# Two attention layers with expert stages: order of the setup, loops, score banks and row maxima

## The chip, the cores and the metric

The kernel runs on one core of a Trainium2 chip. The metric is the device time of one execution in microseconds (us); all times without a unit here are microseconds. The engines are TensorE (PE, with its weight loads shown as PEld), VectorE (DVE), ScalarE (ACT), GpSimd (POOL) and SyncE (SP, which issues most transfers). They work through queues of their own and wait for each other by semaphores.

## What is computed

The input has 16 elements of 512 tokens with 128 features. Each goes through two layers of attention (16 heads of width 8) and experts:

```python
    x = L0_attn_x
    xn = _layernorm(x, axis=-1)
    x = x + _L0_attn_ref(xn, ...) + _L0_ffn_ref(xn, ...)
    xn = _layernorm(x, axis=-1)
    x = x + _L1_attn_ref(xn, ..., L1_attn_rel_emb) + _L1_ffn_ref(xn, ...)
    return x
```

`_L0_attn_ref` is attention within a window of 32 keys ("win"); `_L0_ffn_ref` is causal latent attention ("mla") and 8 experts, the two best for each token. `_L1_attn_ref` is attention over all 512 keys with a table of relative positions ("rel"):

```python
        rel = rel_emb[idx]
        qk = jnp.einsum('bhld,bhrd->bhlr', q, k) / np.sqrt(HEAD_DIM)
        qk = qk + jnp.einsum('bhld,lrd->bhlr', q, rel)
        att = jax.nn.softmax(qk, axis=-1)
```

`_L1_ffn_ref` chooses the two of 8 experts with the greatest distance to their centroids.

## The kernel before

Five programs stand side by side, one for each engine. Stages follow each other: a setup, layer 0 over the 16 elements, the experts of layer 0 over blocks of 512 rows, layer 1 over the 16 elements, its experts, and the sum of the results.

**Setup.** SP issues, in order, the loads of the relative table (L399, L400), 27 loads of weights and biases (L403, among them two of the centroids into hn and h2), the zero rows, three stores of the relative table's parts (L408), twelve loads that build rel_stack (L412), and only then x of element 0 (L475 by L447). DVE clears two pairs of stacks (q_stack, k_stack, L984 to L986) and other tiles, splits the relative table into three parts (L995 to L1000), makes constants from the loads, clears q_parts (L1021), where the relative table's parts lay, and waits for itself at L1022; the norm of element 0 (first_norm_a to first_norm_d, L1285) follows. PE (L1499 to L1501) and ACT (L782, L783) wait for all of the setup before their first work on element 0. From the norm on there is one chain: transposes of xn (project_xn) and of the scaled hn (project_h), projections, a split of q and k into three bfloat16 parts on POOL (split_parts), twelve stores to scratch (store_parts) and the loads of the stacks (load_stacks), from which PE takes its first scores (L1576).

**Loops.** In both layers the first and the last element are written out. The elements between them run in a loop of the engines (Fori: 14 passes in layer 0, and in layer 1 seven passes of two elements). A pass ends with a branch of each engine; semaphore waits inside are made against registers.

**A tile of layer 1.** The 512 queries of an element are cut into 32 tiles (NS) of 16 queries, for all heads and keys. A tile's scores fill two PSUM banks, in four blocks by key tile: scores(t, 0) to scores(t, 3), each 8 matmuls with k (L1875) and 8 with the relative table (L1879). The names of the steps: max_tile (DVE, the big maximum over key tiles and banks, mcol, L1379); transpose_tile_max (PE, two transposes, L1888); then max_row on DVE with the small maximum (cm, L1383), PE's transpose of that (transpose_row_max, L1894), and the split of the row in two bfloat16 parts (crow, L1389 and L1391); shift (PE, 8 matmuls that subtract the row's maximum from the scores in PSUM, L1901); the exponentials (ACT, one instruction per tile, L920). Eight tiles make a quarter; its sum over the keys (sum_quarter, 128 matmuls, L1910) runs in the second tile of the next quarter, then copy_quarter, normalise_quarter and add_quarter on DVE and small transposes and a projection on PE. DVE's other work for the next element (combine, norms, distances, picks) is spread over set tiles, and so are PE's projections (T_XN to T_RANK, L378).

Three pairs of banks go round. tile_bank (L387) turns their order from one element to the next, so that the last tiles of one element and the first of the next share banks; there, shift(t - 2) comes ahead of the scores (L1919), and the wait for the exponentials (L1870) is for one tile later. The order in a tile is written out: on PE scores 0 and 1, shift of t - 2, scores 2, transpose_tile_max of t - 1, scores 3, transpose_row_max of t - 1, then the quarter's work; on DVE max_row of t - 1, max_tile of t, then the rest.

## Time and profile before

| | us |
|---|---|
| median of 3 runs (lowest, highest) | 5015.34 (5011.96, 5028.63) |
| profiled execution | 5013.16 |
| its span, first to last instruction | 5011.3 |
| PE busy | 3768.8 (75%) |
| DVE busy | 2636.5 (53%) |
| ACT busy | 1350.5 (27%) |
| POOL busy | 1298.3 (26%) |

A busy share is a mean over stages with different limits, and the PE's matmuls are pipelined, so a busy PE is not a PE at its peak. In the rows below, a number in square brackets behind an instruction is the idle time of its engine before it, and the name there is what ended that time. "issue" is time in which the engine waited for nothing that the profile shows. The granted clock of PE is given as a share of 2.4 GHz.

### The profile page before, as it was taken

To read this page: it belongs to the slowest core of one execution; us is meant where nothing else is said; L and a number is where in the kernel's file an instruction comes from. 1 tells how busy PE (TensorE), PEld (TensorE's weight loads), DVE (VectorE), ACT (ScalarE), POOL (GpSimd) and SP (SyncE) were. 2 spreads that over 40 slices of the span, in tenths; PEclk is the share of its full clock that TensorE was granted. 3 is DMA by queue.
4 is the path that set the end of the run, shared out by engine and by line. 5 is a ranking of instruction groups with operands and counts; after the bars stand their busy time and mean duration, and the time that the engine had idled before them with its cause. 6 is when DMAs were issued, how large, how long until landed. Compare 5 with 4: busy or idle time off the path is not lost.

```text
span 5011.3 us, 148164 instructions
## 1 busy us (share of the span) xinstructions
PE 3768.8 (75%) x64161; PEld 3022.3 (60%) x64161; DVE 2636.5 (53%) x6136; ACT 1350.5 (27%) x1909; POOL 1298.3 (26%) x1400
## 2 busy tenths in 40 slices
PE   1777777777777776857888888888888888889960
PEld 0555455545455554546777777777877777776630
DVE  5555554555555554225566566666666665663322
ACT  0333323332323332322222222222222222223310
POOL 2222222222222222442221222112221222102237
PEclk9898989898999988978998999999999989999985
DMA  2233333333333321533223333332223333303433
GB/s 45 59 71 67 66 66 67 65 70 67 61 63 61 61 59 41 158 113 75 50 53 66 66 66 61 62 62 60 49 47 59 66 66 63 61 20 121 129 107 101
DMA packets 262165, 347.07 MB, mean 69 GB/s; under 512 B 51832, under 2 KB 225880, under 8 KB 256864
## 3 DMA queue, kind: packets, MB, share of 16 engines
q1 hardware_dynamic: 223968, 250.64, 25.0%
q0 software_dynamic: 31424, 85.75, 5.6%
q8 instruction: 546, 8.95, 0.8%
q10 hardware_dynamic: 6144, 1.06, 0.1%
q14 instruction: 83, 0.68, 0.0%
HBM read 185.35 MB, written 150.91 MB: 67 GB/s over the span
## 4 chain that ended last, share of the span: by engine, by line
PE 50%; DVE 23%; issue 15%; DMA 5%; POOL 3%; ACT 3%; ACTq 1%; SPq 1%; DVEq 0%; POOLq 0%
PE ps L1910 5%; PE ps L1879 5%; DVE cm L1383 4%; DVE mcol L1379 4%; PE ps L1875 4%; PE ps L1901 3%; PE ps L1888 3%; PE ps L1894 3%; PE ps L1816 3%; DMA q_stack<-cpart 2%; POOL probs L773 2%; PE ps L1619 2%; PE ps L1576 2%; DVE negmax L1256 2%; PE ps L1999 2%
## 5 line engine op out<-in xcount | busy, mean ns | idle before, releaser
L920 ACT ACTIVATE probs<-ps 128x1024 f32<-128x1024 f32 x512 | 524.7, 1025 | 1565.8 <-PE ps L1901 1554.3
L1879 PE MATMUL ps<-q_stack,rel_stack 128*128 128x32 bf16 x16384 | 829.6, 193 | 67.2 <-issue 67.2
L1879 PEld LDWEIGHTS ps<-q_stack,rel_stack 128*128 128x128 bf16 x16384 | 629.7, 101 | 68.3 <-issue 68.3
L1379 DVE TENSOR_REDUCE mcol<-ps 128x256 f32<-128x1024 f32 x512 | 627.0, 1225 | 62.1 <-PE ps L1879 40.0
L1208 DVE TENSOR_REDUCE negmax<-ps 128x1 f32<-128x384 f32 (+6 forms) x528 | 415.1, 801 | 270.9 <-PE ps L1578 267.1
L1576 PE MATMUL ps<-k_stack,q_stack 128*128 128x128 bf16 (+3 forms) x1024 | 307.2, 358 | 187.2 <-DVE negmax L1208 114.2
L1383 DVE TENSOR_REDUCE cm<-ps 128x2 f32<-128x256 f32 x512 | 216.8, 424 | 418.1 <-PE ps L1888 416.5
L1875 PE MATMUL ps<-k_stack,probs 128*128 128x32 bf16 x8192 | 370.0, 178 | 56.6 <-DMA k_stack<-scr_rel_q 40.1
L832 ACT ACTIVATE probs<-ps 128x512 f32<-128x512 f32 (+2 forms) x512 | 339.1, 701 | 252.7 <-PE ps L1621 250.8
L1875 PE MATMUL ps<-k_stack,o_raw_win 128*128 128x32 bf16 x8192 | 371.4, 178 | 47.5 <-issue 38.6
L1875 PEld LDWEIGHTS ps<-k_stack,probs 128*128 128x128 bf16 x8192 | 333.2, 98 | 81.2 <-issue 64.6
L1875 PEld LDWEIGHTS ps<-k_stack,o_raw_win 128*128 128x128 bf16 x8192 | 332.9, 98 | 74.2 <-issue 55.8
L1901 PE MATMUL ps<-crow,sel_c 128*128 128x128 bf16 x4096 | 336.7, 229 | 30.0 <-issue 22.3
L1619 PE MATMUL ps<-q_stack,k_stack 128*128 128x512 bf16 (+3 forms) x1024 | 264.1, 319 | 93.0 <-DMA q_stack<-cpart 77.4
L1910 PE MATMUL ps<-probs,v 128*16 128x128 f32 x8192 | 261.6, 289 | 36.0 <-issue 34.8
L1576 PEld LDWEIGHTS ps<-k_stack,q_stack 128*128 128x128 bf16 x1024 | 123.1, 121 | 266.1 <-DVE negmax L1208 140.7
L1901 PEld LDWEIGHTS ps<-crow,sel_c 128*128 128x128 bf16 x4096 | 255.8, 102 | 33.1 <-issue 24.4
L1910 PEld LDWEIGHTS ps<-probs,v 128*16 128x16 f32 x8192 | 231.3, 103 | 55.8 <-issue 39.7
L1888 PE MATMUL ps<-ident,mcol 128*128 128x128 f32 x1024 | 232.1, 311 | 22.4 <-DVE mcol L1379 15.7
L1578 PE MATMUL ps<-causal_qk,identb 128*128 128x128 bf16 x1024 | 245.4, 262 | 0.0
L1389 DVE CAST crow<-ps 2x128 bf16<-2x128 f32 x512 | 142.5, 278 | 192.7 <-PE ps L1894 192.7
L1894 PE MATMUL ps<-ident,cm 128*2 128x128 f32 x512 | 144.0, 281 | 108.9 <-DVE cm L1383 78.0
(309 smaller groups left out, 7014.9 us busy)
## 6 DMA issues: line engine op xcount, KB each, us to landing
yd<-probs SPq DMA_DIRECT2D x78, 256.0 KB, 2.2
scr_mla_q<-q_plain SPq DMA_DIRECT2D x96, 128.0 KB, 2.4
scr_mla_k<-k_parts SPq DMA_DIRECT2D x96, 128.0 KB, 2.4
q_stack<-scr_mla_q SPq DMA_DIRECT2D x16, 768.0 KB
k_stack<-scr_mla_k SPq DMA_DIRECT2D x16, 768.0 KB
scr_win_q<-q_plain SPq DMA_DIRECT2D x96, 128.0 KB, 2.4
scr_win_k<-k_parts SPq DMA_DIRECT2D x96, 128.0 KB, 2.4
q_stack<-scr_win_q SPq DMA_DIRECT2D x16, 768.0 KB
```

The costliest lines, as they stand in the source:

```text
L832: nc.scalar.activation(probs[:, o:o + width], PS[:, bank:bank + n, :].rearrange("p b c -> p (b c)")[:, 0:width], ACT.Exp).then_inc(s_ex["m ...
L920: nc.scalar.activation(pr[:, :, :, l:l + LB], PS[:, b:b + 2, :].rearrange("p b (k h l) -> p (b k) h l", k=2, h=H), ACT.Exp).then_inc(s_ex[ ...
L1208: v.tensor_reduce(negmax[:, h0 // HT, h0 % HT:h0 % HT + nh, j], src, AX.X, ALU.max, negate=True).then_inc(s_mx["mla"], 1)
L1379: v.tensor_reduce(mcol[:, t % 2], src, AX.X, ALU.max).then_inc(s_rm, 1)
L1383: v.tensor_reduce(cm[:], PS[:, 6, 0:2 * P].rearrange("p (c k) -> p c k", c=2), AX.X, ALU.max, negate=True).then_inc(s_rc, 1)
L1576: mm(PS[:, bank + r // per, c:c + keys], q0[:, h, j * P:j * P + P], k0[:, h, 0:keys], start=(r % per == 0), stop=True, skip_group_check=True)
L1619: mm(PS[:, bank, c:c + w], k0[:, h, kt * P:kt * P + P], q0[:, h, kt * P:T], start=(c == 0), stop=True, skip_group_check=True)
L1875: mm(out[:, h:h + 2, :], kp[:, h // 2, kt * P:kt * P + P], qp[:, h:h + 2, l0:l0 + LB], start=(kt % 2 == 0 and h == 0), stop=True, skip_gro ...
L1879: last = mm(out[:, :, 2 * u:2 * u + 2], rel_stack[:, c:c + P], qe[:, :, l0 + 2 * u:l0 + 2 * u + 2], start=False, stop=True, skip_group_che ...
L1888: last = nc.tensor.transpose(PS[:, 6, c * P:c * P + P], mcol[:, t % 2, c * P:c * P + P], ident[:])
L1901: last = mm(PS[:, bank + k // 2, (k % 2) * 2 * P + c * P:(k % 2) * 2 * P + c * P + P], sel_c[:, c, :], crow[:], start=False, stop=True, sk ...
L1910: last = mm(PS[32 * r:32 * r + VW, 7, n * P:n * P + P], vs[par][:, kt, 4 * n + r, :], pr[:, kt, 4 * n + r, :], start=(n == 0 and kt == 0), ...
```

## The change

Setup: SP loads x first, then the weights, then the relative table; the centroids go to o_raw["mla"]. The stores and loads of the relative table come behind the first stack loads (rel_table). DVE clears what the first matmuls need, runs the norm of element 0, waits for the loads, and clears the first pair of stacks, makes the constants, splits the relative table and clears the second pair; the part of k_stack that holds ones is written as 32-bit words. The waits of the other engines are split to match. q_parts is cleared at the end of layer 0.

Loops: each Fori is a Python range, so every pass is written out, on all five engines, and waits are made against constants.

Layer 1: the banks go round over all tiles of all elements. DVE takes the big maximum of tile t first, then the row split (split_row, cut out of max_row) of tile t - 1, then the small maximum of tile t. PE's transpose_tile_max waits for that split; shift comes behind it, ahead of scores 3; the quarter's sum comes a tile later, between scores 0 and 1. ACT takes the exponentials of each bank by themselves, and PE signals and waits by bank.

```diff
-            (hn[:].rearrange("p a b -> p (a b)"),
+            (o_raw["mla"][:, 0, :],
              dram["L1_ffn_centroid"].rearrange("(o e) d -> o (e d)", o=1)[:, 0:4 * D].to_broadcast([P, 4 * D])),
-            (h2[:].rearrange("p a b -> p (a b)"),
+            (o_raw["mla"][:, 1, :],
              dram["L1_ffn_centroid"].rearrange("(o e) d -> o (e d)", o=1)[:, 4 * D:8 * D].to_broadcast([P, 4 * D])),
...
-        def tile_bank(par, t):
-            if t < 0:
-                par, t = 1 - par, t + NS
-            return 2 * ((t if par == 0 else -t) % 3)
+        def tile_bank(g):
+            return 2 * (g % 3)
...
-            sp.dma_start(relx[:, 0:256], rel_t[:, tail:NREL]).then_inc(s_relx, 16)
-            sp.dma_start(relx[:, 256:256 + NREL], rel_t).then_inc(s_relx, 16)
+            load_x(0)
             with nc.allow_non_contiguous_dma(reason="one row repeated, and short biases"):
                 for dst, src in loads:
                     sp.dma_start(dst, src).then_inc(s_load, 16)
+            sp.dma_start(relx[:, 0:256], rel_t[:, tail:NREL]).then_inc(s_relx, 16)
+            sp.dma_start(relx[:, 256:256 + NREL], rel_t).then_inc(s_relx, 16)
             sp.wait_ge(s_vset, 1)
             sp.dma_start(zrow_d.rearrange("a (b c) -> (a b) c", c=P), zero_b[:]).then_inc(s_rel_ld, 16)
-            sp.wait_ge(s_vset, 2)
-            for p in range(3):
-                sp.dma_start(rel_d[p], relp[:, p, :]).then_inc(s_rel_sp, 16)
...
-            sp.wait_ge(s_load, NLOAD)
-            sp.wait_ge(s_vset, 3)
-            sp.wait_ge(s_rel_ld, 208)
+            sp.wait_ge(s_rel_ld, 16)
+
+            def rel_table():
+                sp.wait_ge(s_vset, 4)
...
-            load_x(0)
             store_parts(0, "mla")
+            sp.wait_ge(s_vset, 3)
             load_stacks(0, "mla", 0)
+            rel_table()
+            sp.wait_ge(s_vset, 5)
             first_layer(0, True, False)
-            with sp.Fori(1, B - 1) as i:
+            for i in range(1, B - 1):
                 first_layer(i, False, False)
...
-            with sp.Fori(0, B // 2 - 1) as u:
+            for u in range(B // 2 - 1):
                 second_layer(u * 2 + 1, 1, False)
                 second_layer(u * 2 + 2, 0, False)
...
+            pool.wait_ge(s_load, NLOAD)
             keep_x(0)
...
+            pool.wait_ge(s_vset, 6)
             prep(0, 0)
...
             act.wait_ge(s_load, NLOAD)
-            act.wait_ge(s_vset, 3)
...
+            act.wait_ge(s_vset, 2)
             first_layer(0, True, False)
...
-                    act.wait_ge(s_rsh, i * NS + t + 1)
-                    b = tile_bank(par, t)
+                    b = tile_bank(i * NS + t)
                     l = t % NSQ * LB
-                    nc.scalar.activation(pr[:, :, :, l:l + LB],
-                                         PS[:, b:b + 2, :].rearrange("p b (k h l) -> p (b k) h l", k=2, h=H),
-                                         ACT.Exp).then_inc(s_ex["rel"], 1)
+                    for n in range(2):
+                        act.wait_ge(s_rsh, 2 * (i * NS + t) + n + 1)
+                        nc.scalar.activation(pr[:, 2 * n:2 * n + 2, :, l:l + LB],
+                                             PS[:, b + n, :].rearrange("p (k h l) -> p k h l", k=2, h=H),
+                                             ACT.Exp).then_inc(s_ex["rel"], 1)
...
+            v.memset(PS[:, 6:8, :], 0.0).then_inc(s_vset, 1)
...
+            def clear_stacks(n):
+                v.memset(q_stack[n][:], 0.0)
+                v.memset(k_stack[n][0:96], 0.0)
+                return v.memset(k_stack[n][96:P].bitcast(I32), ONES)
+
             first_norm_a(0)
             first_norm_b(0)
             first_norm_c(0)
             first_norm_d(0)
+            dve.wait_ge(s_const, NCONST)
+            dve.wait_ge(s_load, NLOAD)
+            v.tensor_copy(identb[:], ident[:])
+            v.tensor_scalar_mul(bk0s[:], col["L0_attn_bk"][:], SCALE)
+            v.tensor_scalar_mul(bk1s[:], col["L1_attn_bk"][:], SCALE).then_inc(s_vset, 1)
+            dve.wait_ge(s_vset, 2)
+            clear_stacks(0).then_inc(s_vset, 1)
+            dve.wait_ge(s_vset, 3)
...
+            dve.wait_ge(s_relx, 32)
...
+            clear_stacks(1).then_inc(s_vset, 1)
+            dve.wait_ge(s_vset, 5)
             first_layer(0, True, False)
...
+            dve.wait_ge(s_rel_sp, 48)
+            v.memset(q_parts[:], 0.0).then_inc(s_vset, 1)
             plan(0)
...
                     v.tensor_reduce(cm[:], PS[:, 6, 0:2 * P].rearrange("p (c k) -> p c k", c=2), AX.X, ALU.max,
                                     negate=True).then_inc(s_rc, 1)
+
+                def split_row(t):
                     dve.wait_ge(s_rct, tile(t) + 1)
                     src = PS[0:2, 6, 2 * P:3 * P]
                     if t >= 1 or not first:
-                        dve.wait_ge(s_rsh, tile(t))
+                        dve.wait_ge(s_rsh, 2 * tile(t))
...
                 for t in range(NS):
+                    max_tile(t)
                     if t >= 1 or not first:
-                        max_row(t - 1)
-                    max_tile(t)
+                        split_row(t - 1)
...
+                    if old and t % NSQ == 1:
+                        copy_quarter(e, n)
+                    max_row(t)
+                    if old:
                         if t % NSQ == 2:
                             normalise_quarter(e, "rel", n)
...
-            pe.wait_ge(s_vset, 2)
+            pe.wait_ge(s_vset, 1)
             mm(PS[:, 0, 0:1], before[:], ones_b[:, 0:1], start=True, stop=True).then_inc(s_pcol, 1)
             pe.wait_ge(s_load, NLOAD)
-            pe.wait_ge(s_vset, 3)
-            pe.wait_ge(s_rel_ld, 208)
...
             project_mla_k(0)
+            pe.wait_ge(s_vset, 4)
             first_layer(0, True, False)
...
-                    if kt == 0 and (t >= 3 or not first):
-                        pe.wait_ge(s_ex["rel"], tile(t) - (2 if t >= 1 else 1))
+                    if kt % 2 == 0 and tile(t) >= 3:
+                        pe.wait_ge(s_ex["rel"], 2 * (tile(t) - 3) + kt // 2 + 1)
...
                 def transpose_tile_max(t):
+                    if tile(t) >= 1:
+                        pe.wait_ge(s_rcs, tile(t))
                     pe.wait_ge(s_rm, tile(t) + 1)
...
-                    last.then_inc(s_rsh, 1)
+                        if k % 2 == 1:
+                            last.then_inc(s_rsh, 1)
...
                 for t in range(NS):
-                    if t == 0 and not first:
-                        shift(t - 2)
                     scores(t, 0)
+                    q = (t - 1) // NSQ - 1
+                    if t % NSQ == 2 and (q >= 0 or not first):
...
+                        if q >= 0:
+                            sum_quarter(i, par, q)
+                        else:
+                            sum_quarter(i - 1, 1 - par, NT - 1)
                     scores(t, 1)
-                    if t >= 2 or (t == 1 and not first):
-                        shift(t - 2)
                     scores(t, 2)
                     if t >= 1 or not first:
                         transpose_tile_max(t - 1)
+                    if t >= 2 or not first:
+                        shift(t - 2)
                     scores(t, 3)
                     if t >= 1 or not first:
                         transpose_row_max(t - 1)
...
                 if final:
+                    transpose_tile_max(NS - 1)
                     shift(NS - 2)
-                    transpose_tile_max(NS - 1)
                     transpose_row_max(NS - 1)
...
             pe.wait_ge(s_yc, NB)
+            pe.wait_ge(s_rel_ld, 208)
             prep_xn(0)
```

## Rows read from the trace of the kernel before

**Rows 1.** The page: the span, and the chain's shares by engine.
```profile
span 5011.3 us, 148164 instructions
...
PE 50%; DVE 23%; issue 15%; DMA 5%; POOL 3%; ACT 3%; ACTq 1%; SPq 1%; DVEq 0%; POOLq 0%
```

**Rows 2.** Timeline of the start: start, duration, engine, line, operation [idle before].
```profile
13.97 0.91 SPq L403 DMA_DIRECT2D c_L_ffn_g<-in_L_ffn_g  x2
...
48.62 1.34 DVE L1021 MEMSET q_parts<- 128x1537 uint32 x1 [0.39 <-DVE zq L1019]
...
58.80 1.09 PE L1505 MATMUL ps<-ident,xn 128*128 128x128 f32 x4 [14.11 <-DVE xn L1045]
...
61.29 0.60 ACT L780 ACTIVATE xn_t<-ps 128x512 f32<-128x512 f32 x1
...
64.43 1.11 PE L1505 MATMUL ps<-ident,hn 128*128 128x128 f32 x4 [4.54 <-DVE hn L1040]
...
106.94 0.29 PE L1576 MATMUL ps<-k_stack,q_stack 128*128 128x128 bf16 x1 [33.14 <-DMA k_stack<-scr_mla_k]
```

**Rows 3.** Chain of waits at an element border of layer 0: start, duration.
```profile
451.08 2.69 issue
```

**Rows 4.** Timeline of one plain tile of layer 1, element 3.
```profile
2723.12 1.22 DVE L1379 TENSOR_REDUCE mcol<-ps 128x256 f32<-128x1024 f32 x1
2723.15 0.46 PEld L1901 LDWEIGHTS ps<-crow,sel_c 128*128 128x128 bf16 x8
...
2724.39 0.20 PEld L1888 LDWEIGHTS ps<-ident,mcol 128*128 128x128 f32 x2 [0.28 <-DVE mcol L1379]
...
2724.87 0.42 DVE L1383 TENSOR_REDUCE cm<-ps 128x2 f32<-128x256 f32 x1 [0.53 <-PE ps L1888]
2724.87 0.40 PE L1879 MATMUL ps<-q_stack,rel_stack 128*128 128x32 bf16 x8
...
2725.97 0.28 DVE L1391 TENSOR_TENSOR crow<-ps,crow 2x128 bf16<-2x128 f32 x1
...
2726.28 1.22 DVE L1379 TENSOR_REDUCE mcol<-ps 128x256 f32<-128x1024 f32 x1
```

**Rows 5.** Transfers issued up to 110: size, median time from issue to landing.
```profile
c_L_ffn_g<-in_L_ffn_g SPq DMA_DIRECT2D x2, 0.5 KB, 4.3
```

**Rows 6.** Line L1263, once per element: elements 0 and 1, then 1 to 14.
```profile
L1263 DVE TENSOR_TENSOR yg<-ps,yg x2: 681/681/681, 183.2 to 296.7; 128x512 f32<-128x512 f32 x2
...
L1263 DVE TENSOR_TENSOR yg<-ps,yg x14: 679/680/681, 296.7 to 1840.5; 128x512 f32<-128x512 f32 x14
```

**Rows 7.** Timeline at a border of layer 1 with a branch (elements 2, 3).
```profile
2691.27 1.22 DVE L1379 TENSOR_REDUCE mcol<-ps 128x256 f32<-128x1024 f32 x1
...
2694.52 0.77 PEld L1901 LDWEIGHTS ps<-crow,sel_c 128*128 128x128 bf16 x8 [4.11 <-issue]
...
2700.60 1.23 DVE L1379 TENSOR_REDUCE mcol<-ps 128x256 f32<-128x1024 f32 x1 [0.25 <-issue]
```

**Rows 8.** Timeline at a border of layer 1 without a branch (elements 3, 4).
```profile
2834.56 1.22 DVE L1379 TENSOR_REDUCE mcol<-ps 128x256 f32<-128x1024 f32 x1
...
2839.72 1.23 DVE L1379 TENSOR_REDUCE mcol<-ps 128x256 f32<-128x1024 f32 x1
```

**Rows 9.** Chain of waits in element 0 of layer 1: start, duration.
```profile
2384.49 8.64 issue
```

**Rows 10.** Timeline: big maxima around the quarter's sum and the normalising tile, element 1.
```profile
2427.71 1.22 DVE L1379 TENSOR_REDUCE mcol<-ps 128x256 f32<-128x1024 f32 x1
...
2434.26 1.22 DVE L1379 TENSOR_REDUCE mcol<-ps 128x256 f32<-128x1024 f32 x1
...
2437.55 1.22 DVE L1379 TENSOR_REDUCE mcol<-ps 128x256 f32<-128x1024 f32 x1
```

**Rows 11.** Windows: length, PE, PEld, DVE, ACT, POOL busy, granted clock, DMA, GB/s.
```profile
2720.00:2730.00 10.00, 9.31 (x241) 8.53 (x237) 7.12 (x13) 3.07 (x3) 0.00 (x0) 1.00 0.13 36
2394.00:2397.00 3.00, 2.93 (x49) 2.76 (x47) 0.57 (x2) 1.02 (x1) 0.00 (x0) 0.50 1.00 118
```

More of the change, by code:

```diff
@@ L720, in _ @@
             first_layer(0, True, False)
-            with pool.Fori(1, B - 1) as i:
+            for i in range(1, B - 1):
                 first_layer(i, False, False)
@@ L941, in _ @@
             second_layer(0, 0, True, False)
-            with act.Fori(0, B // 2 - 1) as u:
+            for u in range(B // 2 - 1):
                 second_layer(u * 2 + 1, 1, False, False)
@@ L1456, in _ @@
             second_layer(0, 0, True, False)
-            with dve.Fori(0, B // 2 - 1) as u:
+            for u in range(B // 2 - 1):
                 second_layer(u * 2 + 1, 1, False, False)
@@ L1987, in _ @@
             second_layer(0, 0, True, False)
-            with pe.Fori(0, B // 2 - 1) as u:
+            for u in range(B // 2 - 1):
                 second_layer(u * 2 + 1, 1, False, False)
```

126 lines of the change are left out of this document (55 added, 71 removed).

## The prediction

> **What bounds the kernel now.** I read the chain of waits first [rows 1]. It lies on TensorE (PE) for half of the span and on VectorE (DVE) for a quarter, and 15% is "issue", time in which an engine waits for nothing that the profile shows. No engine is full, so every gain here is a wait that goes. The question is which stage has waits that this change touches. The timeline answers for the start [rows 2]: the first matmul of layer 0 starts at 106.94. The chain at an element border of layer 0 shows 2.69 of issue between two matmul groups [rows 3], where PE's loop branches back. In layer 1 the timeline shows one tile repeating [rows 4]: from one big maximum (mcol) to the next 3.16, and every step waits for the one before it. Maximum, two transposes (tile transpose), small maximum (cm), transpose of cm (row transpose), the two row operations on crow, next maximum: DVE and PE take turns, so this loop is DVE-and-PE latency, not work. PE waits twice in it, before the tile transpose and before the row transpose.
>
> The profiled execution took 5013.16, its span 5011.3 [rows 1]; 1.9 lies around the span, and the median of the runs, 5015.34, is 2.2 higher.
>
> **Setup.** All loads now stand behind x alone, the relative table behind them, and the norm of element 0 runs before the stacks are cleared. Before, the last loads were issued at 13.97 + 0.91 [rows 2] and land 4.3 later [rows 5], so about 19; two table loads leave the queue ahead of them and x enters it, which nearly cancels. PE, ScalarE (ACT) and Pool wait for those loads, so the first transposes go from 58.80 to about 19. Before, the second transposes waited for hn from DVE at 64.43, but xn_t began 2.5 after the first transposes and took 0.60 [rows 2]; hn is now ready early (x lands long before 19), so they start 3.1 after, at 22. From there to the first layer-0 matmul is an unchanged chain of projections, Pool's split, twelve stores and the stack loads: 106.94 - 64.43 = 42.5. That makes 64.5, a gain of 42.4. What could end later: DVE's clearing and constants. The whole old setup on DVE ended at 49.96 [rows 2]; less than half of it is needed for the first stacks, and begun at 19 it is done before the stores near 41; the rest, with the relative table, fits before 64. The three stores and twelve loads of the relative table now sit on SP's queue behind the first stack loads and share the transfer engines with them; SP's next store and load wait behind them, needed only later. I take 1 off for it (0 to 4): **-41.5**. If the cover failed, the whole old setup, 50 long, would have to pass on DVE behind the loads, and the first matmul would come at 69. The memset of q_parts moves to the end of layer 0, ahead of the block plan that starts the expert stage: **+1.4** [rows 2]. The int32 form of the ones halves a memset that is now hidden, and the new o_raw square and sum replaces two of each: 0.
>
> **Loops written out.** Nothing changes in what is executed except the branches and the arithmetic on registers. The register operations cost nothing I can find: element 0 of layer 1 is already written out and its plain tiles take as long as those inside the loop. The branches cost. In layer 0 there are 13 taken branches. The lower bound of one is the 2.69 of issue [rows 3]. The upper bound is from the one line that runs once per element [rows 6]: 113.5 over the border without a branch (elements 0 to 1), (1840.5 - 296.7)/13 = 118.75 over the others, so 5.2. I take 4.0 since part of the 5.2 is the first element's different transfers: 13 x 4.0 = **-52** (-35 to -68). In layer 1 six branches: the border tile with a branch is 2700.60 - 2691.27 = 9.33 [rows 7], without one 2839.72 - 2834.56 = 5.16 [rows 8]; chain to chain the wait itself is 4.11. I take 3.8 each, nearer to this row than to the 2.69 of layer 0: **-23** (-16 to -25).
>
> What the trace shows of fetching speaks against more: in layer 1 PE also stands for 8.64 in mid-tile with no branch near [rows 9], once or twice in each element, while the next element's stacks are loaded. The row shown is from element 0, which is written out before the change too, so this stays. The Trainium skill, "Runtime: NRT & Kernel Launch", section "Instruction fetch mechanics", says that prefetch is sequential and a taken branch forces a fetch, and that fetching in a straight line is mostly hidden. The first half agrees with 2.69 and 4.11, the second not with 8.64. By its second half these stalls would be the loops' and go with them (rival E).
>
> **Banks round over all elements.** Before, the bank order turned at each border, so the old tile's shift and its exponential had to end before the new element's first scores. The border tile takes 5.16 against 3.16 [rows 4, 8]. After, a border is an ordinary tile of 3.26 (below): 15 x 1.9 = **-28**.
>
> **Big maximum ahead of the row.** The new loop, by the waits in the diff: maximum of t; then on DVE the row split of t-1; PE's tile transpose of t now waits for that split; behind it on PE stand the shift of t-1 and the last quarter of the scores of t+1; these release the maximum of t+1. Durations [rows 4]: maximum 1.22 + 0.03; two row operations at 0.31; 0.05 to PE; tile transpose and one score block to its last matmul 2725.27 - 2724.39 = 0.88; the shift between them 0.44; 0.03 back. Sum 3.26 against 3.16. So the plain tile does not get shorter: the wait for the row's round trip goes, and the shift and a score block, which ran beside DVE before, come onto the loop in its place. PE's own work in a tile is about 2.6, so it waits 0.65 once instead of twice a little. I count, per element of 32 tiles:
> - 15 plain tiles, +0.10 each: +1.5.
> - About 11 tiles that carry other DVE work. It now stands behind the small maximum, which ends 1.25 + 0.62 + 0.05 + 0.48 + 0.42 = 2.82 into the tile. A normalising tile (0.60 of work) comes to 3.44, before 2437.55 - 2434.26 = 3.29 [rows 10]: +0.15 each, +1.65.
> - Four tiles with the sum over a quarter. Before 6.55 [rows 10], 3.39 over the plain tile, all of it added. Now it stands between the first and second score blocks and fills PE's wait: 2.6 + 3.4 + 0.25 for the last exponentials = 6.25: -0.3 each, -1.2.
> - A projection on PE fits in the one longer wait, about -0.2.
> Together +1.8 x 16 = **+29** (-0.25 to +0.25 a tile over some 430 tiles is the real uncertainty, so -40 to +90).
>
> **Exponentials by bank.** Two of 128x512 take about 0.60 each (the nearest row is ACT's copy of that size [rows 2]) instead of one of twice the size. ACT is idle most of a tile. PE's next scores wait for a bank's exponentials of three tiles back; the half shift releases the first, which ends about 1.0 after the shift began; PE wants the bank after 0.44 + 0.44 + 0.11 = 0.99. A wait of 0.1 at most falls into PE's 0.65: 0. If that cover were gone it would be 0.1 x 512 = 51.
>
> **The sum.** -41.5 + 1.4 - 52 - 23 - 28 + 29 = -114. 5011.3 - 114 + 1.9 = **4899**, or about 4901 against the median.
>
> **Rivals.**
> A, slower: the clock falls in the tiles. In the plain stretch the granted clock is 1.00, the 2.4 GHz level, with two short waits of PE per tile; it falls to 0.50, 1.2 GHz, behind the long stalls [rows 11]. PE's waits now come in one piece of 0.65. If this lets the clock fall, the new loop suffers more than the old, as the shift is on it: 8 shift loads take 0.77 at the low level against 0.46 [rows 4, 7], with the transposes and scores about 4.0 a tile. On all 430 tiles +300, 5200; it ends slower than before once about 160 tiles, 38%, run low. Against it: the waits of 0.2 to 0.3 before do not do it. Chance 0.06. The Trainium skill, "TensorE: Matmul & The Clock Gate", section "A second HAM failure mode: psum-queue depth-cycling", tells of a kernel that went round PSUM banks with short idle times and whose clock moved between the two levels; by that rule this rival holds, and the steady 1.00 so far disagrees.
> B, about the same: written-out code has to be fetched by every engine in layer 0 too, and one stall like the 8.64 [rows 9] falls on the chain in each of 13 elements: +112, 5011. Against it: layer 0 issues its instructions far more slowly than layer 1. Chance 0.05.
> C, faster: the row split does not hold the tile transpose, and the loop closes on PE's work, about 2.7 a plain tile: 0.5 x 15 x 16 = 120 to 150 more, 4765. It needs the split to end before the maximum of the next tile, which DVE's order forbids. Chance 0.06.
> D, the early start is eaten: the relative table's transfers hold the stacks and SP's queue, the first matmul comes near 85 and layer 0 keeps 2.7 a border: 4940. Chance 0.09.
> E, faster: the stalls inside the tiles of layer 1 go with the loops: 8.64 [rows 9] in each of 16 elements, 138 more, 4761. Against it is the row itself, in code without a loop. Chance 0.04.
>
> **How the numbers follow.** Forecast 0.70, A 0.06, B 0.05, C 0.06, D 0.09, E 0.04. The forecast's own range, from the bounds of layer 0 (+-17), the tiles (-70 to +60, less at 8 in 10) and the setup, is 4840 to 4960; D lies in it, A, B, C and E outside. Range 4830 to 4968. About 0.3% (15) is what a measurement of this kernel can tell from no change: faster by more 0.90 (the forecast, C, D, E and the 0.01 of A that stays short of the point where it costs all), within 0.05 (B), slower 0.05 (the rest of A).
>
> **What would show it.** First layer-0 matmul near 65; no issue gap at the borders of either layer and one border of layer 0 some 114 from the next; a border tile of layer 1 equal to a plain one; a plain tile of 3.2 to 3.3 with one wait of PE before the tile transpose released by crow; tiles with the sum near 6.25; the stalls of 8 still there. The prediction is wrong if plain tiles come below 3.0 or above 3.5, or if the granted clock falls in them.

## The result and the profile after

The changed kernel takes 4840.24 (4835.45 to 4848.68); the kernel before, timed beside it, has a median of 5018.56. The ratio of the two is 0.9645, 95% interval 0.9623 to 0.9667. The forecast was 4899 in a range of 4830 to 4968: the direction and the range hold, but the gain is 178 in place of 114. The profiled execution took 4835.45, its span is 4833.6, 177.7 less than [rows 1]. First the page: span and the chain's shares by engine.

```profile
span 4833.6 us, 143068 instructions
...
PE 52%; DVE 20%; issue 13%; DMA 5%; ACT 5%; POOL 3%; SPq 1%; ACTq 1%; POOLq 0%; DVEq 0%
```

The chain still lies on PE and DVE; the share of "issue" went from 15% to 13%. Where the time went is read from markers that both traces have, with the line that runs once per element of layer 0 (L1263 before, L1227 now) and the first and last big maximum of layer 1:

| stretch | predicted | measured (profiled executions) |
|---|---|---|
| start to the marker of element 0 | -41.5 | 183.2 to 141.4: -41.8 |
| marker of element 0 to that of element 15, layer 0 | -52 | 1766.7 to 1731.1: -35.6 |
| from there to the first maximum of layer 1 (memset, experts) | +1.4 | 337.6 to 341.6: +4.0 |
| first to last maximum of layer 1 | -22 (-23, -28, +29) | 2213.3 to 2106.3: -107.0 |
| behind it | 0 | +2.7 |
| sum | -114 | -177.7 |

The timeline of the kernel after, same columns as [rows 2] and [rows 4]: the start, a plain tile of layer 1, its tenth tile (the second one with a sum), and a border between elements.

```profile
18.49 1.11 PE L1515 MATMUL ps<-ident,xn 128*128 128x128 f32 x4 [9.63 <-DMA c_L_ffn_g<-in_L_ffn_g]
...
21.73 1.09 PE L1515 MATMUL ps<-ident,hn 128*128 128x128 f32 x4 [2.12 <-ACT xn_t L783]
...
65.13 0.27 PE L1586 MATMUL ps<-k_stack,q_stack 128*128 128x128 bf16 x1 [34.06 <-DMA k_stack<-scr_mla_k]
...
2628.84 1.22 DVE L1387 TENSOR_REDUCE mcol<-ps 128x256 f32<-128x1024 f32 x1 [0.46 <-PE ps L1890]
...
2629.99 0.27 DVE L1399 CAST crow<-ps 2x128 bf16<-2x128 f32 x1
2630.29 0.28 DVE L1401 TENSOR_TENSOR crow<-ps,crow 2x128 bf16<-2x128 f32 x1
2630.62 0.20 PEld L1901 LDWEIGHTS ps<-ident,mcol 128*128 128x128 f32 x2 [0.40 <-DVE crow L1401]
...
2630.79 0.54 PEld L1914 LDWEIGHTS ps<-crow,sel_c 128*128 128x128 bf16 x8
...
2631.29 0.31 PEld L1886 LDWEIGHTS ps<-k_stack,o_raw_win 128*128 128x128 bf16 x8
...
2631.99 1.22 DVE L1387 TENSOR_REDUCE mcol<-ps 128x256 f32<-128x1024 f32 x1 [0.47 <-PE ps L1890]
...
2639.95 1.22 DVE L1387 TENSOR_REDUCE mcol<-ps 128x256 f32<-128x1024 f32 x1
...
2642.56 0.69 DVE L1405 COPY o_raw_mla<-ps 128x512 f32<-128x512 f32 x1 [0.90 <-PE ps L1924]
2643.78 0.42 DVE L1391 TENSOR_REDUCE cm<-ps 128x2 f32<-128x256 f32 x1 [0.53 <-PE ps L1901]
2644.12 0.86 DVE L990 BATCH_NORM_STATS2 stats<-res 128x6 f32<-128x128 f32 x4
...
2645.51 1.23 DVE L1387 TENSOR_REDUCE mcol<-ps 128x256 f32<-128x1024 f32 x1
...
2736.42 1.22 DVE L1387 TENSOR_REDUCE mcol<-ps 128x256 f32<-128x1024 f32 x1 [0.46 <-PE ps L1890]
2739.57 1.22 DVE L1387 TENSOR_REDUCE mcol<-ps 128x256 f32<-128x1024 f32 x1 [0.47 <-PE ps L1890]
```

The start is as forecast: first transposes at 18.49, second at 21.73, first matmul of layer 0 at 65.13. A plain tile is 2631.99 - 2628.84 = 3.15, and PE waits once in it, for crow, where the prediction put the wait (0.40 long; the prediction had 0.65); the tenth tile is 5.56; the border tile is 3.15, a plain one. The marker of layer 0 (elements 0 and 1, then 1 to 14), beside [rows 6]:

```profile
L1227 DVE TENSOR_TENSOR yg<-ps,yg x2: 680/680/680, 141.4 to 257.5; 128x512 f32<-128x512 f32 x2
...
L1227 DVE TENSOR_TENSOR yg<-ps,yg x14: 678/680/681, 257.5 to 1763.3; 128x512 f32<-128x512 f32 x14
```

An element of layer 0 takes (1763.3 - 257.5)/13 = 115.8 in place of 118.75; but elements 0 to 1 take 116.1, more than the 113.5 of before.

Two pieces of the chain of waits of the kernel after, in element 3 of layer 1 (start, duration):

```profile
2705.22 8.83 issue
...
2720.78 2.27 issue
```

The windows of the kernel after, same columns as [rows 11], of a plain stretch and around the first of these pieces:

```profile
2627.00:2639.00 12.00, 10.88 (x283) 9.81 (x283) 8.31 (x20) 4.34 (x8) 0.00 (x0) 1.00 0.11 32
2708.70:2718.70 10.00, 4.65 (x85) 4.53 (x86) 2.11 (x4) 1.08 (x2) 0.00 (x0) 0.50 1.04 135
```

The stalls of [rows 9] are still there, in code without any loop. The granted clock is 1.00 in the plain tiles and 0.50 behind a stall, as before.

### The profile page after: what moved, and what is told of

It reads as the page before. It is cut to its first block, busy times and chain, and to the rows that moved or that the text cites. A ratio compares the mean times of both kernels' runs of the same rounds, so it can differ in the third digit from the quotient of the medians.

```text
span 4833.6 us, 143068 instructions
## 1 busy us (share of the span) xinstructions
PE 3689.7 (76%) x64161; PEld 2977.7 (62%) x64161; DVE 2576.2 (53%) x6134; ACT 1381.9 (29%) x2421; POOL 1298.3 (27%) x1400
## 4 chain that ended last, share of the span: by engine, by line
PE 52%; DVE 20%; issue 13%; DMA 5%; ACT 5%; POOL 3%; SPq 1%; ACTq 1%; POOLq 0%; DVEq 0%
PE ps L1890 6%; PE ps L1924 5%; PE ps L1886 5%; DVE negmax L1172 5%; PE ps L1901 4%; PE ps L1914 4%; PE ps L1827 3%; DVE negmax L1220 3%; DMA q_stack<-cpart 3%; POOL probs L776 2%; ACT probs L834 2%; PE ps L1629 2%; PE ps L2016 2%; PE ps L2017 2%; PE ps L1586 2%
## 5 line engine op out<-in xcount | busy, mean ns | idle before, releaser
L924 ACT ACTIVATE probs<-ps 128x512 f32<-128x512 f32 x1024 | 555.9, 595 | 1517.3 <-PE ps L1914 1512.4
L1586 PE MATMUL ps<-k_stack,q_stack 128*128 128x128 bf16 (+3 forms) x1024 | 284.1, 337 | 149.2 <-DVE negmax L1172 112.9
L1886 PEld LDWEIGHTS ps<-k_stack,probs 128*128 128x128 bf16 x8192 | 307.8, 98 | 97.8 <-issue 83.7
L1886 PEld LDWEIGHTS ps<-k_stack,o_raw_win 128*128 128x128 bf16 x8192 | 307.2, 98 | 48.4 <-issue 33.4
L1914 PEld LDWEIGHTS ps<-crow,sel_c 128*128 128x128 bf16 x4096 | 288.2, 102 | 14.9 <-issue 6.0
L1629 PEld LDWEIGHTS ps<-q_stack,k_stack 128*128 128x128 bf16 x1024 | 107.6, 105 | 198.5 <-issue 64.1
L1588 PE MATMUL ps<-causal_qk,identb 128*128 128x128 bf16 x1024 | 224.6, 246 | 0.0
L1024 DVE COPY o_raw_mla<-ps 128x512 f32<-128x512 f32 x64 | 44.2, 691 | 325.0 <-PE ps L1647 325.0
```

The source lines that it names most:

```text
L924: nc.scalar.activation(pr[:, 2 * n:2 * n + 2, :, l:l + LB], PS[:, b + n, :].rearrange("p (k h l) -> p k h l", k=2, h=H), ACT.Exp).then_inc ...
L1586: mm(PS[:, bank + r // per, c:c + keys], q0[:, h, j * P:j * P + P], k0[:, h, 0:keys], start=(r % per == 0), stop=True, skip_group_check=True)
L1588: last = mm(PS[:, bank + r // per, c + keys - P:c + keys], identb[:], causal_qk[:], start=False, stop=True, skip_group_check=True)
L1629: mm(PS[:, bank, c:c + w], k0[:, h, kt * P:kt * P + P], q0[:, h, kt * P:T], start=(c == 0), stop=True, skip_group_check=True)
L1886: mm(out[:, h:h + 2, :], kp[:, h // 2, kt * P:kt * P + P], qp[:, h:h + 2, l0:l0 + LB], start=(kt % 2 == 0 and h == 0), stop=True, skip_gro ...
L1914: last = mm(PS[:, bank + k // 2, (k % 2) * 2 * P + c * P:(k % 2) * 2 * P + c * P + P], sel_c[:, c, :], crow[:], start=False, stop=True, sk ...
```

## The experiments

Ratios are to the kernel before; the changed kernel has 0.9645. The medians come from several sessions, in which the kernel before had 5017.56 to 5023.88, so a difference of two medians of different sessions is uncertain by a few us.

| kernel | median | ratio, 95% interval |
|---|---|---|
| old order and sum's old place | 4888.3 | 0.9738 (0.9722 to 0.9754) |
| sum's old place | 4857.24 | 0.9676 (0.9661 to 0.9691) |
| banks turn at borders | 4876.75 | 0.9713 (0.9695 to 0.9732) |
| one exponential a tile | 4945.4 | 0.9842 (0.9823 to 0.9861) |
| before, loops written out | 4967.52 | 0.9888 (0.9872 to 0.9904) |
| layer 0 in a loop | 4876.8 | 0.9716 (0.9702 to 0.9729) |
| shift cut in two | 4789.67 | 0.9548 (0.9530 to 0.9566) |
| stack loads one by one | 4778.55 | 0.9525 (0.9502 to 0.9547) |
| both of these | 4753.72 | 0.9466 (0.9447 to 0.9485) |
| both, loads in four groups | 4735.89 | 0.9423 (0.9402 to 0.9444) |
| both, loads in three pairs | 4778.01 | 0.9516 (0.9503 to 0.9529) |

**The order of the maxima, undone.** On DVE max_row and split_row of t-1 stand ahead of max_tile again; PE's tile transpose no longer waits for the split, and the quarter's sum is back in its old place. The shift moves on PE:

```diff
                     scores(t, 1)
+                    if t >= 2 or not first:
+                        shift(t - 2)
                     scores(t, 2)
                     if t >= 1 or not first:
                         transpose_tile_max(t - 1)
-                    if t >= 2 or not first:
-                        shift(t - 2)
                     scores(t, 3)
```

> The changed kernel with the old order inside a tile of layer 1: small maximum and row of tile t-1 before the big maximum of t, shift between the second and third score block, no wait of the tile transpose for the row split, and the quarter's sum back at the end of its tile. Setup, written-out loops, banks in the round and exponentials by bank stay. Theory 1, the step of the prediction (this part costs 29): 4840 - 29 = 4811, plain tile 3.16 against 3.26. Theory 2, read from the two traces tile by tile (outside the border tile this part brought 51: 29 in the tenth tile of an element, 22 in the others): 4840 + 51 = 4891, plain tile 3.17 against 3.15, tenth tile near 7.5 against 5.6, border tile plain in both.

4888.3, 48 above the changed kernel: theory 2. The theory of the prediction, 29 below it, falls. The timeline of its tenth tile:

```profile
2654.87 1.22 DVE L1387 TENSOR_REDUCE mcol<-ps 128x256 f32<-128x1024 f32 x1
2659.24 0.69 DVE L1405 COPY o_raw_mla<-ps 128x512 f32<-128x512 f32 x1 [3.15 <-PE ps L1923]
2659.85 0.86 DVE L990 BATCH_NORM_STATS2 stats<-res 128x6 f32<-128x128 f32 x4
...
2661.34 0.42 DVE L1391 TENSOR_REDUCE cm<-ps 128x2 f32<-128x256 f32 x1
...
2662.76 1.22 DVE L1387 TENSOR_REDUCE mcol<-ps 128x256 f32<-128x1024 f32 x1
```

7.89 against 5.56. Two things make the difference. The first is the clock. PE's side of the same stretch, and the windows of the tenth tile in this element and in element 5 (columns as in [rows 11]):

```profile
2653.83 0.37 PE L1906 MATMUL ps<-ident,cm 128*2 128x128 f32 x1 [1.67 <-DVE cm L1391]
2654.14 5.03 PE L1923 MATMUL ps<-probs,v 128*16 128x128 f32 x128
```

```profile
2654.87:2662.76 7.89, 7.82 (x214) 7.00 (x207) 4.22 (x16) 1.08 (x2) 1.05 (x1) 0.87 0.02 4
2929.11:2935.66 6.55, 6.48 (x203) 6.13 (x195) 4.23 (x16) 1.09 (x2) 1.04 (x1) 1.00 0.01 3
```

In the ninth tile of the old order DVE's work for the next element stands ahead of the small maximum, and PE waits 1.67 for it; then the sum runs in part at the low clock. The three kernels with the old order (before, before with loops written out, this one) have this wait in every element but the last. In 10, 12 and 11 of their 16 elements the granted clock of the tenth tile is below 1.00, and the tile takes 7.69 to 9.36; in all others it is 1.00, and the tile takes 6.55, like the other sum tiles. Why the clock falls behind the same wait in some elements and not in others is not shown. In the changed kernel the ninth tile's longest wait of PE is 0.36, and the tenth tile has 1.00 in every element. The second thing is the order (with the sum's place) at full clock, 6.55 against 5.57. In the old order sum, copy, statistics, small maximum and the row's round trip stand in one line on the way to the next big maximum (small maximum and round trip, 2661.34 to 2662.76, add 1.42 behind the statistics). In the new one the small maximum is ahead of the statistics, and the next maximum can follow these at once.

**The sum's place alone.**

```diff
                     scores(t, 0)
-                    q = (t - 1) // NSQ - 1
-                    if t % NSQ == 2 and (q >= 0 or not first):
...
+                        if t % NSQ == 1:
...
+                            sum_quarter(e, p, n)
```

> The changed kernel with only the sum over a quarter moved back: from between the first and second score blocks of the tile after to the end of its old tile. Theory 1, the step of the prediction (0.3 in each of 64 sums): 4840 + 19 = 4859. Theory 2, the traces' difference in the four tiles with the sum (1.6 + 28.9 + 4.1 + 1.8 = 36) is all the sum's place: 4876, with the tenth tile back near 7.5. Theory 3, the tenth tile's gain comes from the new order on DVE and not from the sum's place: at most 4850, tenth tile stays near 5.6.

4857.24, 17 above: theory 1, the 19 of the prediction. The intervals of the two ratios overlap a little (0.9661 to 0.9691 and 0.9623 to 0.9667), but the trace shows the price where it belongs: the second, tenth and eighteenth tiles together are 20 longer over the 16 elements. The tenth tile is 5.95 (median over the elements), so its gain comes mostly from the order, as theory 3 had it. What remains for the order alone is 4888.3 - 4857.24 = 31 of gain; the prediction had it at a loss of 29 + 19 = 48. In the traces of these two runs the tenth tile is 26 longer in all with the old order, 17 of it where the clock fell.

**Banks that turn at borders.**

```diff
-            return 2 * (g % 3)
+            return 2 * ((t if par == 0 else -t) % 3)
...
+                    if t == 0 and not first:
+                        shift(t - 2)
                     scores(t, 0)
```

> The changed kernel with the old rule of banks: the order turns at each border of an element, and the shift of the last tile but one and its exponentials go ahead of the first scores of the new element. Theory 1, the step of the prediction: the border tile goes from 3.15 to about 5.16, 15 x 1.9 = 28, so 4868. Theory 2, the border waited for something else that the written-out code took away: border tile stays near 3.2, 4840.

4876.75, 37 above. The border tiles are 5.46 to 5.70, 36 longer in all; the tiles where no stall lies stay as they were. One border:

```profile
2738.59 1.23 DVE L1388 TENSOR_REDUCE mcol<-ps 128x256 f32<-128x1024 f32 x1 [0.47 <-PE ps L1891]
2744.29 1.23 DVE L1388 TENSOR_REDUCE mcol<-ps 128x256 f32<-128x1024 f32 x1
```

Theory 1, at 2.4 a border in place of 1.9.

**One exponential per tile.**

```diff
-                    for n in range(2):
-                        act.wait_ge(s_rsh, 2 * (i * NS + t) + n + 1)
+                    act.wait_ge(s_rsh, 2 * (i * NS + t) + 2)
...
-                                             ACT.Exp).then_inc(s_ex["rel"], 1)
+                                         ACT.Exp).then_inc(s_ex["rel"], 2)
```

> The changed kernel with one exponential of 128x1024 per tile, waiting for the whole shift, instead of one per bank. Theory 1: the exponentials stay covered in this form too: 4840, plain tile 3.15. Theory 2: the first score block of the next tile but two waits for them: they end 0.24 + 1.03 = 1.27 behind the shift, PE comes there 0.48 + 0.10 = 0.58 behind it, so PE waits 0.69 of which 0.40 is its slack in a plain tile: 0.29 x some 400 tiles = 116, 4956, plain tile 3.4.

4945.4, 105 above: theory 2. The timeline of a plain tile, now 3.40 (3.39 the one below):

```profile
2647.38 1.02 ACT L923 ACTIVATE probs<-ps 128x1024 f32<-128x1024 f32 x1 [2.37 <-PE ps L1913]
...
2648.45 0.27 PEld L1885 LDWEIGHTS ps<-k_stack,o_raw_win 128*128 128x128 bf16 x8 [0.83 <-ACT probs L923]
```

PE stands for 0.83 ahead of a score block until the exponential ends. By bank the wait is gone. So this edit is no gain by itself (in the old order a plain tile takes 3.17 with either form), but without it the new order is slower than the old one: a plain tile of 3.40 against 3.17.

**Only the loops written out, in the kernel before.**

```diff
-            with pe.Fori(1, B - 1) as i:
+            for i in range(1, B - 1):
...
-            with pe.Fori(0, B // 2 - 1) as u:
+            for u in range(0, B // 2 - 1):
```

> The kernel before with nothing but the loops of both layers written out on all five engines; setup, banks, order of the maxima and exponentials are the old ones. Theory 1, the steps of the prediction: 13 x 4.0 in layer 0 and 6 x 3.8 in layer 1, -75, about 4944 against 5019. Theory 2, read from the two traces: layer 0 gives 13 x 2.74 = 36 and layer 1 22, -58, about 4961; an element of layer 0 takes 116, border tiles of layer 1 all near 5.4. Theory 3, the tenth tile of an element, shorter by 1.8 in the changed kernel, and the stalls in the tiles come from the loops: 30 or more further, below 4930.

4967.52, less by 50 as medians and by 56 as the ratio has it: nearest to theory 2. The last tiles of the elements are together 22.6 shorter (the prediction's 23), the tenth tile stays at 7.9, the stalls stay. Theory 3 falls. The three tiles in which the stalls lie came out 8.8 longer in this trace, so the stretch of layer 1 as a whole is only 13.2 shorter; over the other kernels that leave the loads alone, these tiles differ by about as much.

**Layer 0 back in its loop**, in the changed kernel (the same edit undone there):

> The changed kernel with the loop of layer 0 back on all five engines, layer 1 still written out. Theory 1, the step of the prediction (4.0 a branch): 4840 + 52 = 4892. Theory 2, the trace (2.74 an element): 4840 + 36 = 4876, the elements of layer 0 alternating near 117 and 121 again.

4876.8, 37 above: theory 2. With the loop, here and in the kernel before, PE has 13 issue waits of 2.7 to 3.4 in layer 0, one for each branch; in both kernels without it there is none over 0.9. Its marker row:

```profile
L1227 DVE TENSOR_TENSOR yg<-ps,yg x15: 678/680/680, 141.5 to 1803.4; 128x512 f32<-128x512 f32 x15
```

(1803.4 - 141.5)/14 = 118.7 an element, against 115.9 written out. The even alternation of 117 and 121 that theory 2 expected didn't come: elements 1 to 13 go from 116.7 to 121.4 without order.

**x behind the loads.**

```diff
-            load_x(0)
...
                     sp.dma_start(dst, src).then_inc(s_load, 16)
+            load_x(0)
```

> The changed kernel with the load of x moved behind the other loads of the first queue (still ahead of the relative table); everything else of the new setup stays. Theory 1, x leads because its norm is the first chain: x lands near 17.5 instead of 3.7, the row for xn comes 6 and that for hn 10 behind it, so the first transposes start near 24.5 instead of 18.5 and the second near 28.5 instead of 21.7: the first matmul of layer 0 comes 7 later. Theory 2, the clearing of the stacks and the loads set the start anyway: no change. The whole time can tell 7 hardly; the timeline of the start can.

The timeline of its start:

```profile
23.08 1.08 PE L1515 MATMUL ps<-ident,xn 128*128 128x128 f32 x4 [14.20 <-DVE xn L1009]
...
28.71 1.12 PE L1515 MATMUL ps<-ident,hn 128*128 128x128 f32 x4 [4.54 <-DVE hn L1004]
...
71.90 0.27 PE L1586 MATMUL ps<-k_stack,q_stack 128*128 128x128 bf16 x1 [33.81 <-DMA k_stack<-scr_mla_k]
```

Theory 1: 71.90 - 65.13 = 6.8 later, the second transposes at 28.71 again released by hn. So 7 of the 42 are x's place in the queue. The rest must be what else was taken from ahead of the first stacks; its parts were not tested one by one. The one time of the whole, 4840.06, tells nothing, as expected.

**The shift cut in two.** The loop of the tile says that half of the shift may stand behind the last score block:

```diff
                     if t >= 2 or not first:
-                        shift(t - 2)
+                        shift(t - 2, (0,))
                     scores(t, 3)
+                    if t >= 2 or not first:
+                        shift(t - 2, (1,))
```

> The changed kernel with the shift of a tile cut in two on TensorE: the half for the first bank stays between the tile transpose and the last score block, the half for the second bank goes behind that block, and so off the loop of the maxima. Theory 1, a plain tile is the loop big maximum, row split, tile transpose, shift, last score block: it loses half the shift, 0.25, from 3.15 to 2.90, in some 26 of 32 tiles of 16 elements, about 100: 4740. Theory 2, TensorE's own work bounds the tile: PE waits 0.40 in a plain tile, so this is not reached and the result is the same as of theory 1. Theory 3, the second bank's exponentials, 0.48 later, hold the third score block, or the small maximum and DVE's other work hold the tile: 3.1 or more, 4820 to 4840.

The timeline of a plain tile of it:

```profile
2625.93 1.23 DVE L1387 TENSOR_REDUCE mcol<-ps 128x256 f32<-128x1024 f32 x1 [0.24 <-PE ps L1890]
...
2627.71 0.20 PEld L1901 LDWEIGHTS ps<-ident,mcol 128*128 128x128 f32 x2 [0.18 <-DVE crow L1401]
...
2627.88 0.32 PEld L1914 LDWEIGHTS ps<-crow,sel_c 128*128 128x128 bf16 x4
...
2628.63 0.24 PEld L1914 LDWEIGHTS ps<-crow,sel_c 128*128 128x128 bf16 x4
...
2628.86 1.23 DVE L1387 TENSOR_REDUCE mcol<-ps 128x256 f32<-128x1024 f32 x1 [0.25 <-PE ps L1890]
```

A plain tile is 2.93, as the loop says, so the loop is the right one. The whole gains 51, half of the 100: most tiles that carry other work on DVE or PE don't get shorter, and the fifteenth, seventeenth and twenty-second get longer by 0.2. Theory 1 in the plain tiles; the count of tiles was wrong.

**The stack loads of layer 1 one by one.**

```diff
+                    def landed(n):
+                        if n >= 1:
+                            sp.wait_ge(s_stk[a], e * STK[a] + 16 * (n - 1 + 1))
...
+                        landed(3 * n)
                         sp.dma_start(q_stack[par][64 * n:64 * n + 6 * DH], scr[a, name]).then_inc(s_stk[a], 16)
```

> The changed kernel with the six stack loads of the next element in layer 1 issued one after another: each waits on its queue until the one before has landed, so never more than one is under way. What it tests is the step that the stalls inside the tiles stay when the loops go, and what makes them: in the changed kernel a stall of 8.95 and one of 2.39 stand in element 3 while the six loads are under way, and the fetches of PE's code, about 4 apart elsewhere, are 14.5 apart there. Theory 1, the fetch queues behind the loads that are already issued, so with one under way it waits for at most that one: stalls of 4 or less, 7 saved in each of 15 elements, about 105: 4735. Theory 2, the fetch waits as long as there is any load traffic: the same stalls spread over more tiles, 4840. Theory 3, the loads, now one at a time, end too late for the next element (they took 18.8 together and leave some 20 to the border): waits at the border, above 4840.

Waits of PE between 2300 and 4200 in the changed kernel (us in total, times, longest):

```profile
PE ps L1901 <- DVE crow L1401: 90.1, 204, 1.3
PE ps L1924 <- issue: 61.5, 10, 9.6
PE ps L1890 <- issue: 48.0, 8, 8.8
PE ps L1886 <- issue: 40.3, 9, 8.5
```

The same in the kernel with the loads one by one:

```profile
PE ps L1893 <- DMA k_stack<-scr_rel_q: 61.3, 12, 7.7
PE ps L1931 <- issue: 23.2, 10, 3.3
PE ps L1893 <- issue: 22.5, 11, 6.2
```

4778.55, 62 less, not the 105 of theory 1. The three large "issue" waits of the changed kernel, 150 together, fall to 46. Of these 46, three waits of 12.5 in all, among them the longest of 6.2, stand at an element border, where PE in the other elements waits for the last load; inside the tiles about 33 is left, and the longest is 3.3. Theory 1's cause is right. The wait of theory 3 is real too, though the total doesn't rise: PE waits 61.3 at the borders for the last load. One after another the loads take 36; the expectation's 18.8 for all six together is too small, as in element 3 of the changed kernel the last of them lands 24.9 behind the first issue. Both effects are real, so a middle has to be sought.

**Both edits, and the loads in groups.** Loads one by one; then a wait only ahead of loads 1, 3 and 4; then only ahead of 2 and 4:

```diff
-                        if n >= 1:
+                        if n in (1, 3, 4):
```

> The changed kernel with both edits that looked worth it: the shift cut in two around the last score block, and the six stack loads one after another. Theory 1, the two gains are of different tiles and add: 50 + 105, 4685. Theory 2, the loads are not worth it: 4790, as with the cut shift alone. Theory 3, the shorter elements leave the loads too little time: waits at the border of each element and above 4790.

> The kernel with the cut shift and the stack loads in four groups, each group waiting until all before it have landed: one of 768 KB, then two of 384, one of 768, two of 384. One at a time they took 36 from the first issue to the last landing (8.2 + 5.0 + 5.0 + 7.5 + 5.1 + about 5) against 18.8 together, and the next element waited up to 8.0 for the last of them. Theory 1, the groups of two overlap and end near 30, some 6 earlier, and TensorE's stalls stay below 4: the border wait of about 6 goes almost all, 15 x 5 = 75: 4680. Theory 2, the two loads of a group share the transfer engines and end no earlier than one after another: 4754, border wait as before. Theory 3, two under way bring the stalls back: 4754 to 4790, stalls of 5 and more.

> The same with three groups of two loads. Theory 1, less waiting between loads, so the last lands some 25 behind the first issue and no border waits; what is under way at a time is at most 1152 KB instead of 768, so stalls are somewhat longer than with four groups, 2 to 5: 4660 to 4700. Theory 2, as for the four groups: nothing overlaps, 4754. Theory 3, 1152 KB under way already bring back stalls of 6: 4754 to 4790.

4753.72: the gains do not add. The shorter elements leave the loads less time, as theory 3 of the first had it, though not above its 4790; the border tile is 9.3 (8.2 with the loads alone). 4735.89 with four groups is the best kernel here, 0.9423 of the kernel before: the border tile falls to 3.0 at the median, and some of it comes back as stalls (the tiles 26 to 31 together 70 longer), so 18 of the 75 expected. With pairs, up to 1152 KB, the stalls are back (up to 5.6), 4778: its theory 3. How much may be under way at a time is a narrow choice, at 768 KB of large loads here.

## Why the prediction was right, and where not

- **Setup** (-41.5; -41.8) was right in size and in its steps: transposes at 18.49 and 21.73 for 19 and 22, first matmul at 65.13 for 64.5.
- **Memset** (+1.4; +4.0): the memset itself takes 1.34 in its new place. The rest can't be read as its price: the kernel before with only the loops written out leaves the memset where it was, and there the same stretch takes 343.1, more than the 341.6 here; in the kernels of the other experiments it goes from 339.9 to 352.0.
- **Loops of layer 1** (-23) and **banks** (-28) were near: the border tiles lose 22.6 with the loops alone, and undoing the turn costs 37. A border without a branch cost 2.4 over the new plain tile, not the 1.9 of one row; the 5.16 of [rows 8] was among the shortest of its kind (5.15 to 5.63 in the kernel before).
- **Loops of layer 0** (-52; -35.6, and 37 with the loop undone) were too large. The step "I take 4.0" failed. From the marker to the first weight load of PE's sum (L1637, L1647), a stretch that holds the branch, the mean of 13 elements goes from 88.64 to 85.17: a branch is worth 3.5. In the stretch behind it the mean grows from 30.11 to 30.66; with the loop put back in the changed kernel it is 30.56, so that 0.55 can't be called a consequence of the branch. And the 113.5 of [rows 6], read as an element without a branch, is not what such an element takes: written out, elements 0 to 1 take 116.1. Why that element got shorter beside a loop stays open.
- **Maximum ahead of the row** (+29; tiles without the border -51): this step has the wrong sign. Its loop was right: the wait lies where it was put, released by crow, and cutting the shift in it shortens the tile by what it should. The sizes were off. The prediction added "maximum 1.22 + 0.03; two row operations at 0.31; 0.05 to PE", 1.92 (all its terms together make 3.27, not the 3.26 it gives). Measured, from the maximum's start to the tile transpose: 2630.62 - 2628.84 = 1.78; the cast starts 1.15 behind a maximum that is recorded as 1.22 long. The cast needs nothing from the maximum, and starts 0.08 before its recorded end in every tile of layer 1 but the first; the row operation behind it reads the cast, and starts 0.03 after its end. The PE part was 1.35 as forecast: 2631.99 - 2630.62 = 1.37. So the plain tile is 3.15, not 3.26. The same kind of overlap, also behind the small maximum, brings the normalising tile to 3.15 where 3.44 was forecast (3.29 before). These tiles alone would make a small gain; the larger part of the -51, 29, is the tenth tile, next point.
 The Trainium skill, "Perfetto Trace Analysis", section "Optimizing Scalar/DVE Operations", says that the overhead of data access that a profile shows for an instruction is about twice what it keeps the engine busy, because the write-acknowledgement half overlaps with the next instruction. The trace agrees that the next instruction overlaps, by 0.08 at the maximum; which part of the maximum it overlaps no run here shows.
- **The sum** (-0.3 a tile) was right for its place: 17 for 19. The second and the eighteenth tile take 6.43 and 6.18 (medians), around the 6.25 of the forecast. What was missed is the tenth tile, counted with the other sums: it loses 29 over the elements. Of these, 14 are a fall of the clock that no longer comes: in the kernel before, the tile took longer than 6.55 only in the ten elements where the clock fell behind PE's wait of 1.67 in the ninth tile. The other 15 are at full clock, 6.55 to 5.57, since the row's round trip no longer stands behind the copy and the norm's statistics, and since the sum moved (6 by the experiment).
- **Exponentials by bank** (0): no wait shows in the changed kernel, so 0 holds; but the price if the cover were gone was put at 51, and the form it replaces costs 105 in this order. It should have stood as a condition of the new order, not as an edit of its own.
- **Rivals.** A: the clock is 1.00 in plain tiles, it did not happen; in the tenth tile the new order even kept the clock from falling. B: layer 0 shows no stall like [rows 9]; written out, PE has no issue wait over 0.9 there. C: the tile transpose does wait for the split. A version without that wait was not tried, since the split reads bank 6 of PSUM and the transpose writes it. D: the first matmul came at 65.13. E: the stalls stayed, in both kernels without loops, in 15 of the 16 elements (the last has no next one to load for, so E's price was one stall too large).
 The Trainium skill, "Runtime: NRT & Kernel Launch", section "Instruction fetch mechanics", has straight-line fetching mostly hidden. Layer 0 agrees; layer 1 does not while the six stack loads are under way (150 of stalls), and comes nearer to it with one load at a time (33).

So -114 was a sum of -41.5 that was right, two terms near right, one 16 too large, and one of +29 that should have been -51. That the time still lies in the range is partly luck: with the tile step alone corrected, the sum would have given about 4820, below 4830, and the term of layer 0 that was too large brought the time back into it.

## What to carry to other kernels

When a loop runs between engines, write it as start-to-start distances from the trace, not as a sum of recorded durations: 0.1 in 3.2, over 430 tiles, is 43, more than the 29 that this step was forecast to lose. An edit that frees a wait can be worth nothing alone and still be what another edit needs; ask of each part what the others become without it. Once a tile is a chain of waits, look which piece of it need not be in the chain: half a shift moved behind one block gave 51. And read the clock tile by tile: 29 of the gain lay in one tile of 32 that the forecast had counted with the rest, and half of that was a fall of the clock behind a wait one tile earlier.

## What was not expected of the hardware

PE's instruction stream is held up by large loads. The profile shows the fetches of code as packets of 16 KB on a queue of their own, "q8 instruction"; that they are PE's is inferred, since PE runs nearly 130,000 of the 143,068 recorded instructions. The queue between 2680 and 2720 (packets, MB, share), in the changed kernel and then with the loads one by one:

```profile
q8 instruction: 4, 0.07, 0.9%
q8 instruction: 7, 0.11, 1.6%
```

Around the six loads of element 3 (issued 2696.8 to 2700.3, landing 8.2 to 22.0 after their issue), fetches that were 3.5 to 6.8 apart before are 14.5 apart (2696.26 to 2710.77), and PE stops for 8.83. With one load under way at a time they are at most 7 apart in this stretch (until 2722.84), and no stall of PE over 1.5 is left inside its tiles; in other elements some of 2 to 3.3 are. Such a stall is paid for twice: the granted clock is 0.50 for 10 of the microseconds around it, and at that level the eight weight loads of a shift take 0.77 against 0.46 [rows 4, 7].
